# Making and testing the edge flag inside the last panel of an adjacency stream, with the rest of the work in both parts of the branch

**Profile.** The page is one execution under the profiler, slowest core; times in us unless marked ns, Lnnn a source line. Parts: engine busy times, 40 slices in busy tenths (PEclk is TensorE's granted clock), DMA queues, the critical chain, the costliest instruction groups (busy, mean ns, idle before and its releaser), DMA issues.

```text
span 352.8 us, 3035 instructions; the slowest of 8 cores (348.3 to 352.8 us)
## 1 busy us (share of the span) xinstructions
PE 270.8 (77%) x1323; PEld 112.1 (32%) x1323; DVE 68.0 (19%) x102; ACT 39.7 (11%) x75; POOL 1.7 (0%) x11
## 2 busy tenths in 40 slices
PE   0788899867968749679999766775899967798770
PEld 0635534214314212344433111113443321332230
DVE  4288701001004900011800000000051000040022
ACT  1325301001001000413000000002310000300010
POOL 1000000000000000000000000000000000000000
PEclk9989999988989998989999888889899998999995
DMA  7999999999999999999999999999999999999400
GB/s 182 313 336 322 335 325 326 334 335 333 326 323 333 335 341 322 337 327 296 292 324 318 321 333 319 340 335 323 344 332 316 328 340 320 320 311 313 166 0 27
DMA packets 22788, 106.75 MB, mean 303 GB/s; under 512 B 1392, under 2 KB 1648, under 8 KB 17648
## 3 DMA queue, kind: packets, MB, share of 16 engines
q1 hardware_dynamic: 22768, 106.49, 92.3%
HBM read 106.32 MB, written 0.16 MB: 302 GB/s over the span
## 4 chain that ended last, share of the span: by engine, by line
DMA 48%; PE 38%; DVE 4%; ACT 4%; SPq 2%; issue 1%; DVEq 0%; ACTq 0%
DMA own_ring<-slab 48%; PE ps L1894 24%; PE ps L1886 6%; PE ps L1934 4%; ACT own_turned L1716 3%; SPq L1664 2%; PE ps L1875 2%; DVE own_edge L1811 1%; ACT own_h_t L1705 1%; PE ps L1924 1%; PE ps L1922 1%; DVE own_squares L1760 0%; DVE own_centred L1759 0%; DVE own_var L1761 0%; PE ps L1977 0%
## 5 line engine op out<-in xcount | busy, mean ns | idle before, releaser
L1894 PE MATMUL ps<-own_ring,own_emb 128*64 128x512 f32 x800 | 197.1, 639 | 41.5 <-DMA own_ring<-slab 39.7
L1894 PEld LDWEIGHTS ps<-own_ring,own_emb 128*64 128x64 f32 x800 | 57.5, 145 | 163.6 <-issue 98.2
L1886 PE MATMUL ps<-own_ident,own_ring 128*128 128x128 f32 x200 | 32.5, 315 | 19.7 <-DMA own_ring<-slab 16.2
L1886 PEld LDWEIGHTS ps<-own_ident,own_ring 128*128 128x128 f32 x200 | 25.0, 159 | 32.7 <-issue 16.0
L1811 DVE COPY own_edge<-ps 128x512 f32<-128x512 f32 (+1 forms) x6 | 3.6, 602 | 156.4 <-PE ps L1922 153.9
L1716 ACT ACTIVATE own_turned<-ps 128x512 f32<-128x512 f32 x50 | 28.0, 595 | 42.3 <-PE ps L1886 42.1
L1798 DVE TENSOR_REDUCE own_greatest<-own_turned 128x1 f32<-128x10240 f32 (+3 forms) x4 | 27.3, 6817 | 18.8 <-ACT own_turned L1716 18.8
L1934 PE MATMUL ps<-own_turned,own_edge 128*64 128x320 f32 x160 | 26.1, 450 | 2.7 <-DVE own_edge L1811 2.7
L1726 ACT ACTIVATE own_wide<-ps 128x512 f32<-128x512 f32 x6 | 3.4, 595 | 175.3 <-PE ps L1894 175.3
L1776 DVE TENSOR_TENSOR own_h<-ps,own_small 128x512 f32<-128x512 f32 x5 | 3.5, 691 | 70.5 <-PE ps L1875 70.5
L1934 PEld LDWEIGHTS ps<-own_turned,own_edge 128*64 128x64 f32 x160 | 11.4, 140 | 17.6 <-issue 9.2
(11 more groups left out here) (43 smaller groups left out, 32.9 us busy)
## 6 DMA issues: line engine op xcount, KB each, us to landing
own_ring<-slab SPq DMA_DIRECT2D x19, 2048.0 KB, 23.6
own_ring<-slab SPq DMA_DIRECT2D x20, 1536.0 KB, 19.7
own_ring<-slab SPq DMA_DIRECT2D x17, 1024.0 KB, 20.1
own_ring<-slab SPq DMA_DIRECT2D x10, 768.0 KB, 16.8
own_ring<-slab SPq DMA_DIRECT2D x8, 512.0 KB, 15.3
own_ring<-slab SPq DMA_DIRECT2D x2, 1280.0 KB, 12.6
own_x<-x_turned SPq DMA_DIRECT2D x5, 256.0 KB, 12.5
own_ring<-slab SPq DMA_DIRECT2D x4, 256.0 KB, 14.5
```

The lines of the kernel that those rows point to most:

```text
L1886: done = nc.tensor.transpose(k.bank(TURN_BANKS[n % 2], P, m * P), tile(u)[:, at, c:c + P], o.ident[:])
L1894: return nc.tensor.matmul(k.bank(PANEL_BANKS[panel][q // 2], rows=slice(D * half, D * half + D)), o.emb[:, b, :], tile(u)[:, at, q * BANK: ...
```

**Old kernel.**

| | us |
|---|---|
| time, median of 3 runs | 351.88 (351.66 to 352.09) |
| profiled execution, span of the slowest core (core 4) | 352.8 |
| spans of the eight cores | 348.3 to 352.8 |
| PE busy, share of the span | 270.8 (77%) |
| DVE, ACT busy | 68.0, 39.7 |
| queue of the stream, share of 16 DMA engines | 92.3% |
| rate over the span | 302 GB/s from HBM |

**Computes.**

```python
h = maximum(layernorm(x), 0)                     # x: 5120 x 64
u = par_u[0] * par_u[1] * (diag_u[:, None] * h[:nu] @ W_u) + h[:nu]
i = par_i[0] * par_i[1] * (diag_i[:, None] * h[nu:] @ W_i) + h[nu:]
e = concatenate([u, i])
g = adj @ (adj.T @ e)                            # adj: 5120 x 5120, f32
x = x + (g - mu) * rsqrt(var + LN_EPS) * ln_gamma + ln_beta + h
x = x + hypergraph_layers(maximum(layernorm(x), 0), adj)   # zero where pruning leaves no edge
```

**Patch.** The program of `own_rows` is cut in two at tile `EARLY`, the fourth tile of the last panel. A first block holds everything up to there, all loads of the stream, and the making of the flag. `own_rows` returns a function `rest` that writes a second block: the last five tiles, the tail, the store and the wait for it. `program` calls it in both parts of the branch. The greatest of the last panel is taken once its own rows are turned, and the flag follows, ahead of the copy of the panel's result.

```diff
+EARLY_OF_LAST = 3
...
+EARLY = PANEL_END[-2] + EARLY_OF_LAST
...
+    def part_units(late):
+
+        return range(EARLY, len(UNITS)) if late else range(EARLY)
...
+    def sync_part(sp, late):
+        for u in range(EARLY + SLOTS, len(UNITS)) if late else range(EARLY + SLOTS):
...
+            load_tile(sp, u)
+
+        if late:
             sp.wait_ge(x1_ready, OB)
             sp.dma_start(k.out_v, o.rest[:]).then_inc(k.first_stored, 16)
...
+            sp.wait_ge(k.first_stored, 16)
...
             for panel in range(len(PANELS)):
                 greatest(panel)
-                if panel == len(PANELS) - 1:
-                    flag()
-                read_edge(panel)
...
+                if panel < len(PANELS) - 1:
+                    read_edge(panel)
+            flag()
+            vector_early[0] = link.n
+            return
+
+        read_edge(len(PANELS) - 1)
...
+        if not late:
+            rows_early[0] = since
+
+            pe.wait_ge(top_ready, 1)
+            nc.tensor.transpose(k.bank(TOP_BANK, P, rows=slice(0, 1)), o.top[:], o.ident[:]).then_inc(top_turned, 1)
+            return
+
+        last = len(PANELS) - 1
+        turn_edge(last)
...
+    def rest():
+        with nc.Block() as block:
...
+            def _(sp):
+                sync_part(sp, True)
...
+            def _(pe):
+                tensor_part(pe, True)
+
+    return rest
...
 def program(nc, ins, out):
     k = Kernel(nc, ins, out)
-    own_rows(k)
+    rest = own_rows(k)
 
     edges_left = nc.values_load(k.flag[0:1, 0:1], min_val=0, max_val=1)
     with nc.If(edges_left > 0):
+        rest()
         both_layers(k)
-    with nc.Block() as block:
-        @block.sync
-        def _(sp):
-
-            sp.wait_ge(k.first_stored, 16)
-
+    with nc.Else():
+        rest()
```

More of the change, by code:

```diff
@@ L1654, in own_groups @@
                 for b in range(first, min(first + n, OB)) for q in range(chunks)]
-    with nc.Block() as block:
[L1657 to L1665, removed]
-        @block.sync
-        def _(sp):
[L1669 to L1674, removed]
+    vector_early, rows_early = [0], [0]
@@ new lines, in part_units, with load_tile @@
+    def part_units(late):
+        return range(EARLY, len(UNITS)) if late else range(EARLY)
+    def load_tile(sp, u):
+        panel, first, n = UNITS[u]
+        cols = slice(PANEL_AT[panel], PANEL_AT[panel] + PANELS[panel])
+        if u >= SLOTS:
+            sp.wait_ge(tile_used, u - SLOTS + 1)
+        for slab, b, at, size in pieces(first, n):
+            sp.dma_start(tile(u)[:, at:at + size, :], o.slab_v[slab][:, b:b + size, cols])\
+              .then_inc(loaded[u % SLOTS], 16)
+    def sync_part(sp, late):
+        for u in range(EARLY + SLOTS, len(UNITS)) if late else range(EARLY + SLOTS):
+            if u < PARTS:
+                sp.dma_start(o.x[:, blocks(u), :], o.x_v[:, blocks(u), :]).then_inc(x_loaded[u], 16)
+            if u == 0:
+                sp.dma_start(o.small[:], i["small"]).then_inc(weights, 16)
+            load_tile(sp, u)
+        if late:
@@ L1676, in _ @@
             sp.wait_ge(x1_ready, OB)
             sp.dma_start(k.out_v, o.rest[:]).then_inc(k.first_stored, 16)
[L1679 to L1726, removed]
-            root(0)
[L1729 to L1745, removed]
@@ new lines, in sync_part, with gpsimd_part @@
+            sp.wait_ge(k.first_stored, 16)
+    def gpsimd_part(pool):
+        link = Chain(pool, constants)
+        nc.gpsimd.memset(o.top_one[:], 0.0).then_inc(k.begun, 1)
+        link(nc.gpsimd.memset(o.ident[:], 0.0))
+        link(nc.gpsimd.memset(o.fold[:], 0.0))
+        for tensor, base, cols in ((o.ident, 0, P), (o.fold, 0, D), (o.fold, -D, D)):
+            link(nc.gpsimd.affine_select(out=tensor[:], in_=tensor[:], compare_op=ALU.not_equal, fill=1.0,
+                                         base=base, pattern=[[-1, cols]], channel_multiplier=1))
+        link(nc.gpsimd.tensor_scalar(o.centre[:], o.fold[:], -1.0 / D, None, ALU.add))
@@ new lines, in scalar_part, with root, copy_h, copy_own @@
+    def scalar_part(act, late):
+        def root(part):
+            act.wait_ge(var_ready, part + 1)
+            nc.scalar.activation(o.root[:, blocks(part)], o.var[:, blocks(part)], ACT.Sqrt).then_inc(root_ready, 1)
+        def copy_h(part):
+            for j in range(PART // PER):
+                act.wait_ge(ht_done, PART // PER * part + j + 1)
+                at_least(act, hw_done, part)
+                nc.scalar.activation(o.h_t[j][:], k.bank(HT_BANKS[j], rows=slice(0, D)), ACT.Copy).then_inc(ht_copied, 1)
+        def copy_own(u):
+            panel = UNITS[u][0]
+            for n, b, _, q in own_groups(u):
+                if n == groups_before(panel) and panel >= 2:
+                    act.wait_ge(rows_done, panel - 1)
+                    act.wait_ge(greatest_done, panel - 1)
+                act.wait_ge(own_turned, n + 1)
+                nc.scalar.activation(o.turned[panel % 2][:, q * PER:(q + 1) * PER, b * P:(b + 1) * P],
+                                     k.bank(TURN_BANKS[n % 2]).rearrange("p (m c) -> p m c", m=PER), ACT.Copy)\
+                  .then_inc(own_copied, 1)
+        def copy_edge(panel):
+            for c, bank in enumerate(PANEL_BANKS[panel]):
+                n = edges_before(panel) + c
+                act.wait_ge(tile_used, PANEL_END[panel])
+                at_least(act, edge_turned, n - 1)
+                nc.scalar.activation(o.wide[n % 2][:], k.bank(bank), ACT.Copy).then_inc(edge_out, 1)
+        if not late:
+            root(0)
+        for u in part_units(late):
+            panel, first, n = UNITS[u]
+            if 0 < u < PARTS:
+                root(u)
+            copy_own(u)
+            if u in PART_AT:
+                copy_h(PART_AT[u])
+            if first + n == NB:
+                copy_edge(panel)
+        if not late:
+            return
+        act.wait_ge(rows_done, len(PANELS))
+        nc.scalar.activation(o.h2_t[:, 0:ROW_COLS], k.bank(ROW_BANKS[0], ROW_COLS), ACT.Copy).then_inc(h2_out, 1)
+        act.wait_ge(h2_back, 1)
+        nc.scalar.activation(o.squares[:, 0:OB, :], k.bank(BACK_BANK, OB * D).rearrange("p (b d) -> p b d", d=D),
+                             ACT.Square).then_inc(h2_squared, 1)
+        act.wait_ge(h2_var, 1)
+        nc.scalar.activation(o.root[:, 0:OB], o.var[:, 0:OB], ACT.Sqrt).then_inc(h2_root, 1)
@@ new lines, in vector_part, with norm, embed, scale_diag @@
+    def vector_part(dve, late):
+        link = Chain(dve, vector_own, vector_early[0])
+        def norm(part):
+            b = blocks(part)
+            shape = [P, PART, D]
+            x, mean, var, rstd, tmp = o.x[:, b, :], o.mean[:, b], o.var[:, b], o.root[:, b], o.tmp[:, b]
+            dve.wait_ge(x_loaded[part], 16)
+            link(nc.vector.reduce_sum(mean, x, AX.X))
+            link(nc.vector.tensor_scalar(mean, mean, 1.0 / D, None, ALU.mult))
+            link(nc.vector.tensor_tensor(o.centred[:], x, mean.unsqueeze(2).to_broadcast(shape), ALU.subtract))
+            link(nc.vector.tensor_tensor(o.squares[:], o.centred[:], o.centred[:], ALU.mult))
+            link(nc.vector.reduce_sum(var, o.squares[:], AX.X))
+            nc.vector.tensor_scalar(var, var, 1.0 / D, LN_EPS, ALU.mult, ALU.add).then_inc(var_ready, 1)
+            dve.wait_ge(var_ready, part + 1)
+            dve.wait_ge(root_ready, part + 1)
+            inv_sqrt(nc, link, rstd, var, rstd, tmp)
+            link(nc.vector.tensor_tensor(o.centred[:], o.centred[:], rstd.unsqueeze(2).to_broadcast(shape), ALU.mult))
+            nc.vector.tensor_scalar(o.emb[:, b, :], o.centred[:], 0.0, None, ALU.max).then_inc(h_ready, 1)
+            dve.wait_ge(h_ready, part + 1)
+        def embed(part):
+            b = blocks(part)
+            dve.wait_ge(hw_done, part + 1)
+            link(nc.vector.tensor_tensor(o.h[:], k.bank(HW_BANK, PART * D).rearrange("p (b d) -> p b d", d=D),
+                                         o.diag[:, b].unsqueeze(2).to_broadcast([P, PART, D]), ALU.mult))
+            nc.vector.tensor_tensor(o.emb[:, b, :], o.emb[:, b, :], o.h[:], ALU.add).then_inc(e_ready, 1)
+        def scale_diag():
+            dve.wait_ge(weights, 16)
+            link(nc.vector.tensor_tensor(o.par_product[:, 0:1], o.par[:, 0:1], o.par[:, 1:2], ALU.mult))
+            link(nc.vector.tensor_tensor(o.par_product[:, 1:2], o.par[:, 2:3], o.par[:, 3:4], ALU.mult))
+            by_slab = o.diag.rearrange("p (s b) -> p s b", b=OB)
+            for cols, product in ((slice(0, OUB), o.par_product[:, 0:1]), (slice(OUB, OB), o.par_product[:, 1:2])):
+                link(nc.vector.tensor_scalar(by_slab[:, :, cols], by_slab[:, :, cols], product, None, ALU.mult))
+        def own_rest():
+            link(nc.vector.tensor_tensor(o.rest[:], o.x[:, 0:OB, :], o.beta.unsqueeze(1).to_broadcast([P, OB, D]), ALU.add))
+            link(nc.vector.tensor_tensor(o.rest[:], o.rest[:], o.emb[:, 0:OB, :], ALU.add))
+        def greatest(panel):
```

(197 more changed lines are left out.)

149 lines of the change are left out of this document (9 added, 140 removed).

**After the run.** The kernel now needs 1.2% more time.

| | before | after |
|---|---|---|
| time, median | 351.77 us (4 runs, 349.9 to 352.09) | 355.65 us (4 runs, 355.25 to 356.16) |
| ratio to before | 1 | 1.0124, 95% interval 1.0095 to 1.0154 |
| profiled execution: slowest core's span | 352.8 us | 353.5 us (time of this execution 355.25 us) |
| spans of the eight cores | 348.3 to 352.8 us | 349.2 to 353.5 us |

A forecast was written before the change was run, and what follows sets the result against it. The stream of `adj` was taken to bound the kernel, TensorE's work close behind. Sum: 351.9 - 3.8 (end) + 3.3 (crossing in the middle) + 1.6 (code beside the stream, clock) = 353.0 us, between 350.5 and 356.0.

The forecast's parts named there:

- What leaves the end: End of the kernel: barrier, flag load, branch and start of the code behind it go; about 3.8 us gone.
- All loads issued before the cut, the stream runs on: Cut in the last panel: the stream continues, but the barrier waits for SyncE, through with issuing only at 322.8.
- The crossing takes what it took at the end, 3.3 us net: Between the last panel's third and fourth tile: same crossing as at the end; end near 339.6, not 336.35; 3.3 us added.
- 322.8 + 0.4 + 0.5 + 3.7: At the cut: SyncE through at 322.8, barrier 0.4 us, load 0.5 us, branch 3.7 us; TensorE resumes near 327.6.
- The 1.6 us for code beside the stream and for the clock: At the cut: estimated 1.6 us added for code arriving beside a full stream and TensorE's clock perhaps returning late.
- A pause of 7.0 us: At the cut: TensorE's pause grows from 1.6 to some 7 us.
- The strongest way to the other side: At the cut: code as fast as over idle queues, clock full, only 3.3 us added; 351.0 us; faster by over 0.2%: 0.28.

**Why the forecast had the direction right and the size too small.**

**The main cause.** The forecast had a loss of 1.1 us, 353.0 against 351.9 us; 3.9 us were measured, 355.65 against 351.77 us, which is inside its range of 350.5 to 356.0 us and near the upper end. The kernel got slower because the flag's test in the middle stalls TensorE for 9.2 us after its third tile of the last panel, where it waited 0.6 us before. 7.3 us of that (median; 6.5 to 8.0 us) is the branch, held until the code behind it has come; at the end of the kernel before it was 3.7 us, since no stream was in the queues. With the same cut but no test at all the kernel was 1.3% faster than before, and with the cut and the test left at the end it was as fast as before (ratio 1.0016, 0.9981 to 1.0051), while the changed kernel beside it was 1.6% slower. So it is the place of the test and not the cut into two blocks.

**What leaves the end: right.** The forecast took 3.8 us out of the end, because the branch and its code would no longer stand behind the store. The stretch from the store's issue to the end shrank from 6.0 to 2.2 us, 3.7 us by the medians before rounding. The old kernel with flag load, branch and the second layer left out confirms the price from the other side: 2.2 us behind the store, 3.4 us faster (356.15 to 352.72 us).

**All loads issued before the cut, the stream runs on: right.** In the changed kernel the last four tiles' matmuls wait for no data. But SyncE was no brake of the size assumed. The forecast let the barrier wait for SyncE until 2.2 us after the row products, a figure of the one core read; the median of the kernel before was 1.5 us, and that of the changed kernel 0.7 us (1.9 us in its repeat on another chip). On its slowest core the flag's load began 1.6 us after the row products, not 2.6 us.

**The crossing takes what it took at the end, 3.3 us net: right in mechanism, for idle queues only.** With the last loads left out, so that the queues were idle at the branch, it held TensorE 3.4 to 3.8 us, just the old figure. (The forecast's terms, 322.8 + 0.4 + 0.5 + 3.7, make 327.4 us and not the 327.6 us that it went on with. The 0.4 us of the barrier stand in none of the rows by themselves; they are the gap between the end of the store's issue, 347.06, and the flag's load at 347.5.)

**The 1.6 us for code beside the stream and for the clock: this is the step that failed.** The forecast named both effects and put 1.6 us on them together without a row behind either. Code beside the stream: the branch took 7.3 us instead of 3.7 us, 3.6 us alone, shown by the run with idle queues in the otherwise same program. The page "Runtime: NRT & Kernel Launch" of the Trainium skill, section "Instruction fetch mechanics", says that a taken branch outside the window already fetched forces a fetch by DMA before the engine goes on; the traces agree, with 0.05 MB in five packets on the instruction queues during the branch in both kernels, and they add what the page doesn't price, 3.7 us idle and 7.3 us under load. The clock: the fourth tile took 5.8 us instead of 3.65 us, 2.2 us more, at 0.50 of full speed, the 1.2 GHz level, after the engine had stood still for 9 us. Either effect alone is more than the 1.6 us, and they make 5.8 us together.

Three things that came from reading one core go against that. A pause of 7.0 us was forecast with the branch at its idle price, so 10.6 us with 3.6 us more, and 9.2 us were measured: the rest of the pause was 1.4 us shorter, since SyncE was through sooner. The median core had waited 0.6 us before, where the core read had waited 1.6 us, which puts 1.0 us back. And the last four tiles ran in 7.0 us, where the median core of before took 7.9 us, since half the cores had come to them with a low clock: 0.9 us off. Up to small gaps this is what the stages say: the store was issued 7.4 us later, against a forecast of 3.3 + 1.6 = 4.9 us, so about 4.1 us belonged in the place of the 1.6 us. The 2.5 us between them are nearly all of the 2.65 us between 353.0 and 355.65 us.

**The strongest way to the other side, code arriving as fast as over idle queues and the clock staying full: neither held.** With the queues made idle the first did, and even then the pause of 5.1 to 5.5 us lowered the clock: the first tile took 5.3 to 6.6 us. So a full clock was not to be had even with code that comes as fast as at the end; the fetch at its idle price already makes a pause of over 5 us.

**How the waits of the stream fit in.** TensorE had slack here, 2.4 us before the fifth tile on the slowest core of before, and it does pay for a short pause: a barrier of 1.2 to 3.7 us at this very cut, even with a slow tile behind it, left the store's issue at 26.2 us after the row products, as before. A pause of 9 us is beyond it. When TensorE came back, the stream needed 3.7 us more (median), and TensorE 6.7 us to get through the fourth tile and its row products; from there nothing was left to wait for, and each further microsecond of pause went straight to the end.

**Moving it later is no way out.** With the test after seven of the eight tiles the branch held only 3.3 to 3.8 us, the stream being over, and the kernel was 5.7 us slower than before (361.84 against 356.15 us). No tile is left to hide the crossing, and most of the tail ran at 1.2 GHz: the row products of the last panel took 3.7 to 4.5 us instead of 2.4 us.

**Open.** How the stream delays the fetch isn't settled. The packets of code take as long beside the stream as without it (0.3 to 0.7 us for 8 KB), and the first of them starts 2.9 us later, so the delay lies ahead of them and not in the moving of their bytes; whether it is their turn at the DMA engines, or the way to there, these runs don't tell. The page "DMA: Bandwidth & Descriptors" of the Trainium skill, section "Queues, rings and completion order", has each DMA engine take turns between its queues, a packet at a time; a wait of that kind would lie ahead of the packets too, and no run here shows that it is this one.

**What to carry to other kernels.**

A test can be cheaper at the end, over idle queues, than in the middle of a full stream, beside which its code has to come: price the crossing by rows of a branch under load, or, where there are none, by twice the idle one, as here (7.3 against 3.7 us). A pause of an engine is free only as far as the waits that follow it reach; count them up before a block boundary is put in, and for TensorE add the first matmuls at the low clock, which a dense stretch gives back after some microseconds and a sparse tail late or not at all. Read the clock and the waits of the stage on all cores before you write a sum from one: here the one core read kept its clock where four of eight had lost it. When spans of single executions vary by more than the effect, compare stages from a common point, over all cores.

**What the runs showed of the hardware.**

- A taken branch into code not yet there held TensorE for 3.3 to 4.2 us over idle queues (four kernels, all cores) and for 6.4 to 8.0 us beside a stream at some 305 GB/s. The first packet of code started 0.8 to 0.9 us into the branch in the one case and 3.8 to 4.2 us in the other (medians of the kernels); the packets themselves took no longer. The branch's own row shows it for TensorE alone; on the other engines the branch reads 45 to 73 ns, and their next row comes microseconds later all the same (ScalarE: 348.1 to 351.5 us in the kernel before).
- Around a barrier between two blocks TensorE did no tile for 1.2 us when no other engine was late (1.0 us of it idle), and for up to 3.7 us when SyncE was still issuing loads beside the full stream.
- After the pauses of 8.5 to 10.5 us in the changed kernel the granted clock stood at its lower level, 0.50, on all eight cores, and the tile behind took 5.1 to 6.0 us instead of 3.65 us. Pauses of only 5.1 to 5.5 us, with idle queues, cost no less: 5.3 to 6.6 us. Waits for data of 2.5 to 2.6 us brought it down on four of the eight cores of the kernel before, while one of 2.35 us on core 4 left it at 1.00.
- A tail of small matmul groups with gaps between them left the clock at 0.50 for 17 us on one core; four of eight cores had the last group back at full speed.
